# First row maxima in the projection program, and a new order of side pieces in a selective scan

## The diff under test

`first_groups` allocates the buffers that `project` and `attend` now share. `project` loads the stacks of groups 0 and 1 in its tile 3, makes the 32 row maxima of group 0 behind its last tile, and splits and stores the first half of them; `attend` starts with its first group. In `scan` the pieces have other slots, a unit's sum stands behind the side products of its slot, the two halves of z are made in their own tile, the variance and the norm use `w0`, the norm is finished in slot 1 of the next tile, and softplus takes one ScalarE pass less in each half.

```diff
 # project, SyncE
-                if t == NT - TPB:
+                if t == TPB + 1:
                     for u in range(CHUNKS):
-                        sp.wait_ge(parts_out[u], OUT * t)
-                    load_stack(sp, split_scr, q_stack, k_stack, 0, stack_in)
+                        sp.wait_ge(parts_out[u], OUT * TPB)
+                    for g in range(2):
+                        load_stack(sp, split_scr, begun[f"qs{g}"], begun[f"ks{g}"], g, stack_in)
 # project, TensorE, behind the last tile
+            pe.wait_ge(stack_in, 2 * STACK_LOAD)
+            for n in range(PAIRS):
+                half, j, qt = n // (PAIRS // 2), n % (PAIRS // 2) // 4, n % 4
+                if n == 0:
+                    pe.wait_ge(rotated, (NT - 1) * SIDES * ROTS + ROTS + 4)
+                elif n == 1:
+                    pe.wait_ge(summed, NT * CHUNKS)
+                else:
+                    pe.wait_ge(unit_max, n - 1)
+                for kh in range(2):
+                    mm = nc.tensor.matmul(max_banks[n % 2][:, kh], begun["qs0"][0:SROWS, half, j, qt * P:(qt + 1) * P],
+                                          begun["ks0"][0:SROWS, j, kh * TW:(kh + 1) * TW], start=True, stop=True)
+                mm.then_inc(unit_ready, 1)
 # project, VectorE, behind the last tile
+            for n in range(PAIRS):
+                half, i = n // (PAIRS // 2), n % (PAIRS // 2)
+                dve.wait_ge(unit_ready, n + 1)
+                nc.vector.tensor_reduce(row_max[:, half, i:i + 1], max_banks[n % 2][:].rearrange("p a t -> p (a t)"),
+                                        AX_X, ALU.max).then_inc(unit_max, 1)
...
 # attend, TensorE (and as much on VectorE): the prologue goes
-            pe.wait_ge(stack_in[0], STACK_LOAD)
-            for n in range(HU):
...
-            pe.wait_ge(neg_ready, 1)
-            pe.wait_ge(reduced, UNITS + MB)
-            pe.wait_ge(ones_set, 6)
+            pe.wait_ge(ones_set, 1)
             groups(pe, body)
 # scan, TensorE: slots
                 for n in range(NS):
-                    if t * NS + n >= LAG:
-                        unit_sum(t * NS + n - LAG)
-                    if n == 0:
-                        if t >= TPB:
-                            pe.wait_ge(x_new, DC * (t - 2) + 1)
-                            out(t - 2, 1, w0)
-                        if more and t + 1 >= TPB:
-                            var(t + 1)
+                    if t and more and n == 0:
+                        var(t + 1)
+                    if t >= TPB and n == 2:
+                        pe.wait_ge(z_kept, DC * t)
+                        out(t - 2, 1, w1)
                     if more:
-                        if n == 2:
+                        if n == 3:
                             parameters(t + 1)
-                            if t + 1 < TPB:
-                                pe.wait_ge(z_kept, DC * (t + 1))
+                        if n == 4:
+                            if t >= TPB:
+                                pe.wait_ge(x_new, DC * (t - 1))
+                            pe.wait_ge(z_kept, DC * t)
                             u_taps(t + 1, 0, (0, 1), w1[:])
-                        if n == 3:
-                            u_taps(t + 1, 0, (2, 3), w1[:])
-                        if n == 4:
+                        if n == 5:
                             pe.wait_ge(par_kept, t + 2)
                             step_size(t + 1, 0, w0[:])
-                        if n == 5:
+                            u_taps(t + 1, 0, (2,), w1[:])
+                        if n == 6:
+                            u_taps(t + 1, 0, (3,), w1[:])
+                        if n == 7:
+                            pe.wait_ge(split, SPLIT * (t + 1) + 2)
+                            step_size(t + 1, 1, w0[:])
+                        if n == 8:
                             pe.wait_ge(u_kept, DC * (t + 1) + 1)
                             u_taps(t + 1, 1, (0, 1), w1[:])
-                        if n == 6:
-                            pe.wait_ge(split, SPLIT * (t + 1) + 2)
-                            step_size(t + 1, 1, w0[:])
+                        if n == 9:
                             u_taps(t + 1, 1, (2, 3), w1[:])
...
+                    if t * NS + n >= LAG:
+                        unit_sum(t * NS + n - LAG)
 # scan, ScalarE: slots (before -> after)
-  0 guess   3 keep_par   4 silu_u 0   5 soft_split 0   6 soft_split 1, two soft_exp   7 soft_log   8, 10 soft_one and
-  soft_less_one   9 silu_u 1   12 silu_z(t+1, 0)   14 silu_z(t+1, 1)   15 square
+  0 silu_z(t-1, 1)   1 guess   4 keep_par   6 soft_split 0   7 silu_u 0   8 soft_split 1   9 two soft_exp   10 soft_log
+  11 soft_one 0, silu_u 1   12 soft_one 1   13 silu_z(t, 0)   15 square
 # scan, VectorE: slots
-  1 gate   7, 9 soft   11 centre   13, 15 add(t-1)   15 finish(t+2)
+  1 finish(t+1)   2 gate   3 add(t-2, 1)   11, 12 soft   13 centre   15 add(t-1, 0)
```

More of the change, by code:

```diff
@@ L116, in semaphores, with first_groups, project @@
         return range(self.numbers[0], self.numbers[-1] + 1)
-def project(nc, io, xT, vT, split_scr, q_stack, k_stack):
+def first_groups(m):
+    units = G * QT
+    return {n: m.sb(n, shape, dt) for n, shape, dt in (
+        ("qs0", [P, 2, G, TW], BF16), ("qs1", [P, 2, G, TW], BF16), ("ks0", [P, G, S], BF16), ("ks1", [P, G, S], BF16),
+        ("ident", [P, P], F32), ("row_max", [P, 2, units // 2], F32), ("neg_max", [units // 2, 2, P], F32),
+        ("neg_rest", [units // 2, 2, P], F32), ("neg_parts", [units // 2, 2, 3, P], BF16))}
+def project(nc, io, xT, vT, split_scr, begun):
     SIDES = 2
@@ L127, in project @@
         m = Mem(nc, ctx)
-        ident = m.sb("ident", [P, P])
+        ident, row_max, neg_max, neg_rest, neg_parts = (
+            begun[n] for n in ("ident", "row_max", "neg_max", "neg_rest", "neg_parts"))
         mean_w = m.sb("mean_w", [P, P])
@@ L152, in project @@
         norm_bank, lat_bank = m.bank("norm_bank"), m.bank("lat_bank")
-        comp_bank = [m.bank(f"comp_bank{c}") for c in range(DC)]
-        rot_bank = [m.bank(f"rot_bank{c}") for c in range(DC)]
+        comp_banks, rot_banks = (ctx.enter_context(nc.psum_tensor(n, [P, DC, TW], F32)) for n in ("comp_banks", "rot_banks"))
+        comp_bank, rot_bank = ([banks[:, c] for c in range(DC)] for banks in (comp_banks, rot_banks))
         ident_in, consts_in = m.sem("ident_in"), m.sem("consts_in")
@@ L164, in project @@
         rest_ready, low_kept, v_kept = m.sem("rest_ready"), m.sem("low_kept"), m.sem("v_kept")
-        stack_in = m.sem("first_stack_in")
+        stack_in, neg_in = m.sem("first_stack_in"), m.sem("first_neg_in")
+        unit_ready, unit_max, top_ready, turned, neg_ready, neg_split, ones_set = (
+            m.sem(n) for n in ("unit_ready", "unit_max", "top_ready", "first_turned", "first_neg", "first_split", "first_ones"))
         parts_out = [m.sem(f"parts_out{u}") for u in range(CHUNKS)]
@@ L181, in project @@
         OUT = 16 * NG
+        PAIRS = G * QT
+        max_banks = (rot_banks, comp_banks)
         block = ctx.enter_context(nc.Block())
@@ L218, in _ @@
                                      parts[n * (P // NG):(n + 1) * (P // NG), u]).then_inc(parts_out[u], 16)
-            sp.wait_ge(stack_in, STACK_LOAD)
+            sp.wait_ge(neg_split, 4)
+            for part in range(3):
+                sp.dma_start(begun["qs0"][SROWS + part:SROWS + part + 1, 0], neg_parts[:, 0, part, :]).then_inc(neg_in, 16)
+            sp.wait_ge(stack_in, 2 * STACK_LOAD)
             for u in range(CHUNKS):
                 sp.wait_ge(parts_out[u], OUT * NT)
+            sp.wait_ge(neg_in, 48)
         @block.gpsimd
@@ L226, in _ @@
             nc.gpsimd.memset(eps_col[:], EPS).then_inc(consts_set, 1)
+            pool.wait_ge(consts_set, 2)
+            for g in range(2):
+                nc.gpsimd.memset(begun[f"ks{g}"][SROWS:MROWS], 1.0).then_inc(ones_set, 1)
+                pool.wait_ge(ones_set, g + 1)
             def lower_parts(t, side):
@@ L257, in _ @@
             lower_parts(NT - 1, 0)
+            pool.wait_ge(neg_ready, 1)
+            nc.gpsimd.tensor_copy(neg_parts[:, 0, 0], neg_max[:, 0]).then_inc(neg_split, 1)
+            pool.wait_ge(neg_split, 1)
+            nc.gpsimd.tensor_tensor(neg_rest[:, 0], neg_max[:, 0], neg_parts[:, 0, 0], ALU.subtract).then_inc(neg_split, 1)
+            pool.wait_ge(neg_split, 2)
+            nc.gpsimd.tensor_copy(neg_parts[:, 0, 1], neg_rest[:, 0]).then_inc(neg_split, 1)
+            pool.wait_ge(neg_split, 3)
+            nc.gpsimd.tensor_tensor(neg_parts[:, 0, 2], neg_rest[:, 0], neg_parts[:, 0, 1], ALU.subtract)\
+                .then_inc(neg_split, 1)
         @block.tensor
@@ L328, in compact @@
                         pe.wait_ge(summed, t * CHUNKS + (1 - side) * DC - DC + c + 1)
-                    mm = nc.tensor.matmul(comp_bank[c][:], wkc[:, cols] if side == 1 else wq[:, 0, cols], ct[:, side],
```

(151 more changed lines are left out.)

47 lines of the change are left out of this document (18 added, 29 removed).

## The program it belongs to

```python
x = x + attention(layernorm(x))      # 16 heads of 16, rotary and compressed parts of q and k
x = x + ffn(layernorm(x))
x = x + selective_scan(layernorm(x)) # the scan below
x = x + ffn(layernorm(x))

# attention: softmax(query key^T / scale) value, then Wo
# scan, per batch, channel d (256) and state n (16):
dt = softplus(dt_unproj @ W_dt.T + b_dt)
u  = silu(causal_conv(x @ W_x.T))
A  = -exp(A_log); A_tilde = exp(dt * A); B_tilde = (A_tilde - 1) / A
h[t] = A_tilde[t] * h[t-1] + B_tilde[t] * B_proj[t] * u[t]
y[t] = sum_n C_proj[t] * h[t] + u[t] * D_param
out  = (y * silu(x @ W_z.T)) @ W_out.T
```

## The kernel as it stood

| | us |
|---|---|
| runs (median) | 2173.44, 2175.66, 2182.08 (2175.66) |
| profiled execution: own time / span | 2169.98 / 2168.2 |
| span 0 to 184: projection | TensorE busy 155.50, VectorE 127.70 |
| span 184 to 219: rest of the prologue of `attend` | TensorE busy 28.54, VectorE 33.67 |
| span 219 to 950: attention | TensorE busy 718.04, VectorE 651.00 |
| whole span, busy: TensorE, VectorE, ScalarE, GpSimd | 1956.7, 1670.9, 1068.8, 764.7 |

### Profiler output for the unedited kernel

How to read it: one execution, slowest core, us unless ns; L and a number is a source line. 1 busy time by engine, 2 the same in 40 slices (tenths; PEclk the granted TensorE clock), 3 DMA queues, 4 the chain that set the end, 5 groups by cost and what they waited for, 6 DMA issues and landing times. The chain is left out here.

```text
span 2168.2 us, 25354 instructions
## 1 busy us (share of the span) xinstructions
PE 1956.7 (90%) x6830; PEld 727.2 (34%) x6830; DVE 1670.9 (77%) x2439; ACT 1068.8 (49%) x1412; POOL 764.7 (35%) x523
## 2 busy tenths in 40 slices
PE   8996999999999999989999978887887887779997
PEld 4440232332322323323444423333332332234443
DVE  5887898998989989935655568898988989845554
ACT  3440666666666666661222256656656655212221
POOL 2664000000000000000000059898889989810000
PEclk9995999999999999999999989999999998889998
DMA  3463122211121322023000024444444444310000
GB/s 106 112 125 70 36 45 58 52 40 46 40 46 40 63 46 41 16 69 127 0 0 0 0 80 115 111 113 107 105 115 99 116 108 107 78 40 20 10 19 29
DMA packets 94828, 138.36 MB, mean 64 GB/s; under 512 B 13633, under 2 KB 52945, under 8 KB 93169
## 3 DMA queue, kind: packets, MB, share of 16 engines
q1 hardware_dynamic: 94704, 136.86, 26.2%
HBM read 110.34 MB, written 26.08 MB: 63 GB/s over the span
## 5 line engine op out<-in xcount | busy, mean ns | idle before, releaser
L864 DVE TENSOR_REDUCE mx<-max_bank 128x1 f32<-128x512 f32 x960 | 618.0, 687 | 57.7 <-PE max_bank L762 57.3
L852 ACT ACTIVATE probs<-score_bank 128x1024 f32<-128x1024 f32 x512 | 496.6, 1021 | 294.9 <-PE score_bank L776 294.3
L1621 PE MATMUL ys_bank<-outs,rec_diag 128*128 128x512 f32 x512 | 280.7, 676 | 118.8 <-POOL outs L1557 107.2
L762 PE MATMUL max_bank<-ks,qs 96*128 96x512 bf16 x960 | 333.5, 388 | 0.0
L776 PE MATMUL score_bank<-qs,ks 99*128 99x512 bf16 x1024 | 310.8, 386 | 14.6 <-issue 13.0
L1549 POOL TENSOR_TENSOR ring<-u,bc 128x1024 f32<-128x1024 f32 x128 | 301.1, 2359 | 10.0 <-ACT u L1743 10.0
L1557 POOL TENSOR_TENSOR outs<-ring,bc 128x1024 f32<-128x1024 f32 x112 | 263.9, 2357 | 54.8 <-DVE ring L1956 54.8
L819 PE MATMUL o_bank<-probs,vg 128*32 128x512 f32 x2048 | 272.7, 605 | 0.6 <-ACT probs L852 0.5
L1794 ACT ACTIVATE a_bank<-dt,decay_s 128x512 f32<-128x512 f32 x256 | 171.2, 685 | 167.3 <-DVE ring L1956 153.6
L728 POOL CAST neg_parts<-neg_max 16x128 bf16<-16x128 f32 x32 | 9.0, 281 | 682.6 <-DVE neg_max L877 682.6
L1297 PE MATMUL hid_bank_f<-xn_f,wfc_f 128*128 (+1 forms) x512 | 239.1, 600 | 8.3 <-DVE xn_f L1045 5.1
(11 more groups left out here) (198 smaller groups left out, 2056.0 us busy)
## 6 DMA issues: line engine op xcount, KB each, us to landing
bc<-bc_scr SPq DMA_DIRECT2D x128, 512.0 KB, 4.9
qk_parts<-parts SPq DMA_DIRECT2D x128, 96.0 KB, 1.9
qs<-qk_parts SPq DMA_DIRECT2D x128, 64.0 KB, 4.2
o_scr<-o_sb SPq DMA_DIRECT2D x32, 256.0 KB, 2.1
ks<-qk_parts SPq DMA_DIRECT2D x16, 384.0 KB, 4.6
xin<-in_x_dram SPq DMA_DIRECT2D x8, 512.0 KB, 4.0
ks<-qk_parts SPq DMA_DIRECT2D x16, 256.0 KB, 3.4
qs<-qk_parts SPq DMA_DIRECT2D x32, 128.0 KB, 4.7
```

The costliest lines, as they stand in the source:

```text
L762: nc.tensor.matmul(max_bank[(r + a) % MB][:], qs[r][0:SROWS, half, j, qt * P:(qt + 1) * P], ks[r][0:SROWS, j, kh * TW:(kh + 1) * TW], star ...
L852: nc.scalar.activation(probs[:, s % 2, 2 * pair:2 * pair + 2], score_bank[pair][:], ACT.Exp, scale=SOFTMAX_SCALE).then_inc(probs_ready, 1)
L864: nc.vector.tensor_reduce(mx[:, a // HU, a % HU:a % HU + 1], max_bank[(r + a) % MB][:], AX_X, ALU.max)\
L1621: mm = nc.tensor.matmul(y_bank[f][:], rec_diag[:, f * NS + n], outs[:, g % OUTS, f], start=(n == 0), stop=(n == NS - 1))
```

## Timing with the edit

The edit saved 2.3% of the run time.

The changed kernel takes 2126.99 us (median of four runs, 2126.21 to 2131.88) against 2178.87 us for the kernel before in the same runs (2173.44 to 2184.44). The ratio is 0.9766, with a 95% interval of 0.9734 to 0.9799: 2.0 to 2.7% faster. The two profiled executions have spans of 2168.2 and 2124.8 us, a difference of 43.4 us, and the stages are compared on these two.

A forecast was written before the change was run, and what follows sets the result against it. VectorE was taken to set the end at the seam; in the scan VectorE and GpSimd were near their floor, the rest waits. Savings of 8 + 28 = 36 us take 2175.7 to 2140 us, range 2110 to 2165.

The forecast's parts named there:

- the seam: Between projection and attention: row-maximum reductions start once VectorE ends its last projection piece; 8 of 11.21 us idle time saved.
- the scan: In the scan's tiles: about 28 of VectorE's 65.4 us waits for decays, variance guess and output products come back.
- the two deductions: Between projection and attention, off 11.21 us: about 2 us for ending the projection program later, 1 us for waiting stores.
- Order: Scan, TensorE: side products ahead of the unit sum; with ScalarE's later pieces, removes most of its two 32.7 us waits.
- slots: Scan: ScalarE's piece one or two slots behind its product; with side products first, removes most of two 32.7 us waits.
- near their floor: Steady scan tile of 80 us: VectorE busy 72.17, GpSimd 71.44, both near minimum; the remaining 8 us are waits.
- Slots with two table loads: Scan: slots with two activation table loads still hold up decays, one reason only about 28 of 65.4 us return.
- The way to end slower: Scan, slots 3 and 4: TensorE stalls delay step size and taps; VectorE loses 24 us over eight tiles: 2192 us.

## Looking back

### Why the prediction held in direction and fell short in size

The forecast was 36 us, 8 from the seam and 28 from the scan, with 2140 us; measured were 2126.99 us, about 52 below the kernel before and inside the range of 2110 to 2165. In the profiled pair the difference is 43.4 us: there the scan gave 37.8 us instead of 28 (unit loop and prologue), and of the seam's lead 5.7 us instead of 8 were left at the scan. The rest of the 52 us is the distance of the profiled execution before from its median.

**The main cause** is the place of one call in TensorE's list. In each slot of the scan TensorE first summed a unit that GpSimd (in two of sixteen units VectorE) had to weigh before, and only then made the side products (variance, parameters, step size, taps) of the neighbouring tile. With nothing but that call moved behind the side products, the kernel took 2129.45 us instead of the 2164.81 of the new projection and attention with the old scan (the seam alone): 35.4 of the about 38 us by which the whole change lies below the seam alone. By the ratios to the kernel before in the same runs, it is 1.7% of the time, of 2.0% in all. The unit loop, from VectorE's first scaling to its last scan, then took 564.4 us, as long as in the whole change (564.6), against 600.7.

One tile shows how. Before, from the parameters to the second step-size product (start, length, engine, line, work, idle before and releaser):

```profile
1512.57 2.34 POOL L1557 TENSOR_TENSOR outs<-ring,bc 128x1024 f32<-128x1024 f32 x1
...
1514.96 1.98 PE L1621 MATMUL ys_bank<-outs,rec_diag 128*128 128x512 f32 x4 [2.09 <-POOL outs L1557]
...
1516.78 1.88 PE L1573 MATMUL work<-xn_s,wpar_s 128*96 128x512 f32 x4
...
1524.40 3.42 PE L1621 MATMUL ys_bank<-outs,rec_diag 128*128 128x512 f32 x4 [2.30 <-DVE gy L1925]
...
1539.47 1.88 PE L1621 MATMUL ys_bank<-outs,rec_diag 128*128 128x512 f32 x4
...
1541.28 1.12 PE L1573 MATMUL work<-par,wdt_s 64*128 64x512 f32 x2
...
1542.44 0.69 ACT L1760 ACTIVATE e_part<-work,b_dt_s 128x512 f32<-128x512 f32 x1 [5.30 <-PE work L1573]
...
1544.63 1.30 ACT L1794 ACTIVATE a_bank<-dt,decay_s 128x512 f32<-128x512 f32 x2
1545.36 0.69 DVE L1947 SCALAR_TENSOR_TENSOR ring<-a_bank,ring 128x512 f32<-128x512 f32 x1 [2.75 <-ACT a_bank L1794]
...
1547.32 2.36 POOL L1557 TENSOR_TENSOR outs<-ring,bc 128x1024 f32<-128x1024 f32 x1 [4.12 <-DVE ring L1956]
```

GpSimd weighs, TensorE stands 2.09 us for that and sums, and only then come the parameters. The next sum, of the tile's first unit, stands 2.30 us for VectorE's gate, and its four products take 3.42 us instead of 1.88. From there TensorE works without a wait, sums ahead of side products, to the step size at 1541.28; the sum right ahead of it (1539.47) is of a unit that VectorE weighs and waits for nothing. ScalarE has stood 5.30 us for the step size, so the next decays are late, VectorE stands 2.75 us, and GpSimd in turn 4.12 us. The wait goes round through four engines, and no single busy share shows it. The same piece with only the call moved:

```profile
1506.15 1.88 PE L1661 MATMUL ys_bank<-outs,rec_diag 128*128 128x512 f32 x4
...
1516.08 1.12 PE L1613 MATMUL work<-par,wdt_s 64*128 64x512 f32 x2
...
1517.24 0.69 ACT L1800 ACTIVATE e_part<-work,b_dt_s 128x512 f32<-128x512 f32 x1 [0.43 <-PE work L1613]
...
1520.67 5.31 PE L1661 MATMUL ys_bank<-outs,rec_diag 128*128 128x512 f32 x12
```

Each side product now comes one unit's sum earlier: the sum of the tile's first unit (1506.15) no longer waits for the gate, the step size stands ahead of the sum of its slot, and ScalarE waits 0.43 us. The Trainium skill, "TensorE: Matmul & The Clock Gate", section "Step-by-step: what each phase is for", says that matmuls stay in program order and only weight loads are pulled ahead; this trace agrees, with the step size at 1541.28 behind the sum at 1539.47, and at 1516.08 ahead of the sum at 1520.67.

Step by step:

- *The seam: the 32 reductions start as soon as the projection ends; 8 us.* Right in the mechanism. The first scores came 10.2 us earlier, and with the seam alone the kernel took 2164.81 us against 2173.75, 8.9 us less (4 to 12 by the interval). That this is so near 8 is partly luck: in the profiles the attention stage took some 4 to 5 us of the lead back, for which the forecast had no term. Of the two deductions, 1.6 us passed from the last reduction to the scores (2 were allowed), and the row maxima began at 169.47 us against the 168.6 hoped for; no run shows the 1 us for stores behind the stack loads by itself.
- *The scan: 28 of VectorE's 65.4 us of waiting come back.* This term was mis-sized. 38.3 us came back: 12.6 of the waits for decays, all 15.4 for the guess and 10.3 of those for output products. The unit loop became 35.2 us shorter and the scan's prologue 2.6.
- *Order (the sum behind the side products) and slots (the pieces at other places in the lists) were taken for one mechanism.* They are two that remove the same waits. The new slots with the unit sum at the head took 2142.5 us, 22.3 below the seam alone, so they help by themselves, the pass that ScalarE saves included; on top of the order they add nothing in the loop (564.4 and 564.6 us). In that kernel the parameters stand behind the sum of their tile's first unit, and TensorE stood 49.9 us there until VectorE had gated the tile before. One slot taken alone does harm: with only the end of the norm moved to slot 1 the kernel took 2191.26 us, 26.5 above the seam alone.
- *VectorE and GpSimd were both called near their floor.* For GpSimd that was no bound. With GpSimd weighing only half of the columns, the other half left out of its work, the changed kernel took 2128.0 us, no less than with all of them. A busy share of 96% was no bound: VectorE waited only 1.4 us for GpSimd's inputs in the whole changed scan. That VectorE's own work is the floor fits its 75.94 busy us of 80, but no run took work off it.
- *Slots with two table loads still hold up the decays.* The decays are indeed the wait that stayed (23.9 us), and ScalarE sets them: one more pass in each half of softplus, 11 us of ScalarE, raised that wait to 33.1 us and the loop to 574.6 (VectorE's scalings were 10 ns longer in that profile, so the wait is the safer figure). So the pass that the change saves is worth about 9 us in the new slots. The prediction said nothing of it; it looked for operations removed from VectorE, and this one goes from ScalarE. That table loads are the part of ScalarE's time that counts was not tried.
- *The way to end slower: TensorE stalls for VectorE at slots 3 and 4.* These stalls exist (9.1 us before the parameters, 6.0 before the taps), and a longer one that the forecast does not name, 35.3 us for the last step of softplus, but ScalarE's wait before the step size fell from 32.7 to 8.9 us all the same.

Since the order alone gives the same loop with more ScalarE passes, and a pass costs about 9 us in the new slots, the new slots seem to cost about as much as the saved pass gives. This is a subtraction of runs and not shown; the new order with old slots and the saved pass was not run.

### What to carry to other kernels

Where an engine with an ordered list serves a main chain and side work, put the piece that can start at once ahead of the one that waits for the slowest partner, and judge it by who waits behind the piece, not by the engine's busy share. Before laying slots out anew, move one call and measure: order and slots removed the same waits here, and one slot moved alone made the kernel slower. That an engine is busy 96% does not make it the bound: see whether taking work off it shortens the time, as it did not here.

### What the runs showed of the hardware

A lower clock of TensorE goes with the loss of about half of the seam's gain in the profiled execution. From the first exponentials of the attention stage to the last, 741.8 us passed before (220.3 to 962.1) and 746.5 after (210.0 to 956.5), with the same 512 of them. Two stretches of 100 us, first before, then after (PE, PEld, DVE, ACT, POOL busy, then granted clock as a share of full speed, and DMA):

```profile
315.00:415.00 100.00, 97.16 (x548) 29.30 (x546) 90.96 (x150) 65.35 (x68) 6.68 (x18) 1.00 0.21 47
415.00:515.00 100.00, 97.11 (x543) 29.23 (x536) 89.52 (x147) 64.51 (x67) 8.63 (x23) 0.98 0.21 44
```

```profile
305.00:405.00 100.00, 97.44 (x536) 29.36 (x532) 88.72 (x145) 63.98 (x67) 6.72 (x18) 0.97 0.20 46
405.00:505.00 100.00, 97.45 (x524) 29.16 (x521) 87.57 (x143) 62.49 (x65) 6.71 (x18) 0.95 0.22 44
```

TensorE is as busy as ever, but short pieces are at the lower level (1.2 instead of 2.4 GHz): the mean of these two stretches falls from 0.99 to 0.96, 6 us in 200, about what the stage is longer. The pieces follow pauses of TensorE, of which this stage has four, of 2.5 to 2.9 us; in the changed kernel the lower level came after each of them, in the kernel before after three. After 2.56 us without work, up to 352.01, the granted clock of the changed kernel was 0.50 from 352 to 358; the kernel before paused 2.85 us up to 362.05 and had 1.00 from 362 to 368, while after its next pause (2.89 us, up to 502.84) it had 0.72 from 503 to 509. In six of the seven kernels with the new attention program the stage took 744.3 to 748.3 us, but 740.6 (211.7 to 952.3) in the one with the extra ScalarE pass, so it is not the seam's doing every time. Whether a pause is followed by the lower level is decided by something that these runs do not show.

GpSimd and VectorE read and write side by side all through the scan, and halving GpSimd's weighing did not make VectorE's scaling shorter: 674 ns at the median, against 676 in the kernel that was run beside it with all of GpSimd's work.
